# A mixture of experts on 16 slot tiles: the first product in three 64-channel blocks on the two row halves of the array

**Profile.** How to read it: one execution, slowest core, us unless ns; L and a number is a source line. 1 busy time by engine, 2 the same in 40 slices (tenths; PEclk the granted TensorE clock), 3 DMA queues, 4 the chain that set the end, 5 groups by cost and what they waited for, 6 DMA issues and landing times.

```text
span 188.5 us, 3187 instructions
## 1 busy us (share of the span) xinstructions
PE 168.2 (89%) x1072; PEld 146.6 (78%) x1072; DVE 94.4 (50%) x277; ACT 61.8 (33%) x147; POOL 103.0 (55%) x219
## 2 busy tenths in 40 slices
PE   7999998899996799237999799999999999999980
PEld 5777775468764587137989689999999999999960
DVE  1107999899878892685962022442222222201045
ACT  0354727675444364940021042222222222221000
POOL 1599966851004304107876788887888787322212
PEclk9999999999999999755899999999999999999998
DMA  5997059999999800001223820000000222001333
GB/s 183 321 395 304 0 156 273 276 283 286 286 265 308 314 13 5 0 2 56 83 83 85 287 63 3 0 0 5 0 0 24 75 73 66 21 27 32 83 141 97
DMA packets 13635, 23.44 MB, mean 124 GB/s; under 512 B 1788, under 2 KB 10001, under 8 KB 13491
## 3 DMA queue, kind: packets, MB, share of 16 engines
q1 hardware_dynamic: 10862, 18.68, 32.5%
q0 software_dynamic: 1248, 2.76, 4.1%
q10 hardware_dynamic: 1508, 1.80, 3.0%
HBM read 17.92 MB, written 5.31 MB: 123 GB/s over the span
## 4 chain that ended last, share of the span: by engine, by line
PE 68%; DVE 11%; POOL 7%; DMA 6%; issue 4%; ACT 2%; DVEq 0%; ACTq 0%; POOLq 0%
PE ps L1177 20%; PE ps L1190 15%; PE ps L1051 7%; DVE conv L746 6%; PE ps L986 6%; POOL slot_rows L483 5%; PE ps L1112 2%; PE ps L974 2%; PE ps L965 2%; PE ps L994 2%; PE ps L1113 2%; DMA diag_s<-slot_results 2%; DMA arena<-slot_rows 2%; PE ps L995 1%; DMA slot_rows<-sent,slots 1%
## 5 line engine op out<-in xcount | busy, mean ns | idle before, releaser
L1177 PE MATMUL ps<-conv 128*128 128x128 f32 x384 | 45.8, 276 | 1.4 <-ACT conv L663 1.4
L1177 PEld LDWEIGHTS ps<-conv 128*128 128x128 f32 x384 | 44.9, 192 | 2.1 <-ACT conv L663 2.1
L746 DVE SCALAR_TENSOR_TENSOR conv<-conv,vecs 128x240 f32<-128x240 f32 (+1 forms) x94 | 36.8, 449 | 7.5 <-ACT conv L553 7.0
L1190 PE MATMUL ps<-w_s,conv 128*128 x192 | 33.5, 326 | 0.0
L932 DVE COPY arena<-ps 128x192 f32<-128x192 f32 x16 | 5.7, 358 | 51.4 <-PE ps L1190 51.4
L1190 PEld LDWEIGHTS ps<-w_s,conv 128*128 128x128 f32 x192 | 30.9, 190 | 0.0
L663 ACT COPY conv<-ps 128x256 f32<-128x256 f32 x16 | 6.0, 373 | 64.9 <-PE ps L1168 51.4
L491 POOL DMA_INDIRECT slot_results<-arena,home x16 | 17.7, 1109 | 15.1 <-DVE arena L932 12.1
L986 PE MATMUL ps<-arena 128*128 128x288 f32 x72 | 17.6, 406 | 0.0
L483 POOL DMA_INDIRECT slot_rows<-sent,slots x10 | 11.8, 1184 | 10.4 <-DVE slots L856 7.6
L986 PEld LDWEIGHTS ps<-arena 128*128 128x128 f32 x72 | 13.7, 190 | 3.7
(11 more groups left out here) (230 smaller groups left out, 253.6 us busy)
## 6 DMA issues: line engine op xcount, KB each, us to landing
w_s<-in_w SPq DMA_DIRECT2D x8, 576.0 KB, 14.2
w_s<-in_w SPq DMA_DIRECT2D x8, 384.0 KB
slot_rows<-zero SPq DMA_DIRECT2D x1, 2048.0 KB, 23.2
arena<-in_x SPq DMA_DIRECT2D x4, 432.0 KB, 9.5
w_s<-in_w SPq DMA_DIRECT2D x8, 192.0 KB
pw_s<-in_pw SPq DMA_DIRECT2D x1, 1152.0 KB, 11.5
arena<-slot_rows SPq DMA_DIRECT2D x1, 1024.0 KB, 6.5
route_s<-in_route SPq DMA_DIRECT2D x1, 579.5 KB, 11.2
```

The source lines that it names most:

```text
L746: ins = nc.vector.scalar_tensor_tensor(out=o, in0=a, scalar=w, in1=o, op0=ALU.mult, op1=ALU.add)
L1177: last = mm(p1_ps[i % 2][:, c * P:(c + 1) * P], w1_cur[:, i % 2, k * F + c * P:k * F + (c + 1) * P], xs[:, i % 2, k * P:(k + 1) * P], star ...
L1190: last = mm(y_ps[i % 2], hT[:, i % 2, k * P:(k + 1) * P], w2_flat[:, bass.ds(expert * (FK * D) + k * D, D)], start=(k == 0), stop=(k == FK ...
```

**Old kernel.**

| What | us |
| --- | --- |
| median of 3 runs | 189.84 (189.61 to 190.26) |
| the profiled execution, its own time | 190.31 |
| its span in the profile | 188.5 |
| PE busy | 168.2 (89%) |
| DVE busy | 94.4 (50%) |
| ACT busy | 61.8 (33%) |
| POOL busy | 103.0 (55%) |
| L1177, first product, PE busy, x384 | 45.8 |
| L1190, second product, PE busy, x192 | 33.5 |

**Computes.**

```python
topv, topi = jax.lax.top_k(probs, K)                  # K = 2 of E = 8
topv = topv / jnp.sum(topv, axis=-1, keepdims=True)
comb = jnp.sum(topv[..., None] * jax.nn.one_hot(topi, E, dtype=x.dtype), axis=2)
h = jax.nn.gelu(jnp.einsum('bnd,edf->bnef', x, w1) + b1)   # D = 192 -> F = 768
y = jnp.einsum('bnef,efd->bned', h, w2) + b2               # F = 768 -> D = 192
ffn_out = jnp.einsum('bne,bned->bnd', comb, y)
return ffn_out + bk_scale * spec_out
```

**Patch.** The first product takes the 192 channels as three blocks of 64. Two output blocks of 128 hidden channels are made side by side, one from partitions 0 to 63 and one from 64 to 127, each into a PSUM bank of its own; so there are 18 products over 64 rows for each tile instead of 12 over 128. To have each block of channels on both halves, the transposes (or the one-hot products) turn channels 0 to 127 and 64 to 191, and ScalarE makes three copies instead of one. The weights are laid out for this on the host, the bias stands beside them as six columns, and the Gelu is six instructions with a bias instead of one. The weight ring's slot comes free with the Gelu and no longer with the product. The loads of the first weights are one per expert; the memset of the zero rows, which the loads waited for, is gone. Of the 12 half-height products of the warm-up 4 stay.

```diff
+W1C = 3 * (F // 2) + FK
-        w1_s = sb("w1_s", [P, E, 2, F])
+        w1_s = sb("w1_s", [P, E, W1C])
-        p1_ps = (psf[:, 0:F], psf[:, 2 * 512:2 * 512 + F])
+        p1_ps = [[ps[:, 2 * r + h, 0:F // 2] for h in range(2)] for r in range(2)]
...
-            sp.wait_ge(w1_zero, 1)
             for e in range(E):
-                sp.dma_start(w1_s[:, e, 0, :], w1[e, 0:P, :]).then_inc(d_w1, 16)
-                sp.dma_start(w1_s[LO, e, 1, :], w1[e, P:D, :]).then_inc(d_w1, 16)
+                sp.dma_start(w1_s[:, e, :], w1[:, e, :]).then_inc(d_w1, 16)
                 sp.dma_start(w2_s[:, e, :, :], w2[e]).then_inc(d_w2, 16)
-            sp.dma_start(w1_s[DB:DB + 1, :, 1, :], b1).then_inc(d_w1, 16)
...
-            nc.gpsimd.memset(w1_s[HI, :, 1, :], 0.0).then_inc(w1_zero, 1)
...
-                nc.scalar.copy(xs[:, i % 2, :], xg_ps).then_inc(xs_rdy, 1)
+                nc.scalar.copy(xs[:, i % 2, 0:2 * P], xg_ps).then_inc(xs_rdy, 1)
+                nc.scalar.copy(xs[LO, i % 2, 2 * P:], xg_ps[HI, P:]).then_inc(xs_rdy, 1)
+                nc.scalar.copy(xs[HI, i % 2, 2 * P:], xg_ps[LO, 0:P]).then_inc(xs_rdy, 1)
...
-                nc.scalar.activation(hT[:, i % 2, :], p1_ps[i % 2], ACT.Gelu_apprx_tanh).then_inc(hT_rdy, 1)
+                for c in range(FK):
+                    nc.scalar.activation(hT[:, i % 2, c * P:(c + 1) * P],
+                                         p1_ps[i % 2][c % 2][:, c // 2 * P:(c // 2 + 1) * P], ACT.Gelu_apprx_tanh,
+                                         bias=w1_cur[:, i % 2, W1C - FK + c:W1C - FK + c + 1]).then_inc(hT_rdy, 1)
...
                 if i >= 2:
-                    dve.wait_ge(p1_mm, i - 1)
+                    dve.wait_ge(hT_rdy, FK * (i - 1))
                 nc.vector.tensor_copy(w1_cur[:, i % 2, :],
-                                      w1_flat[:, bass.ds(expert * (2 * F), 2 * F)]).then_inc(w1_cur_rdy, 1)
+                                      w1_flat[:, bass.ds(expert * W1C, W1C)]).then_inc(w1_cur_rdy, 1)
...
-            for k in range(6):
+            for k in range(2):
                 for b, r in enumerate((LO, HI)):
                     mm(ps[:, b, 0:P], zero[r, 0:P], zero[r, 0:P], start=True, stop=True)
...
-                nc.tensor.transpose(xg_ps[:, P:], xg[:, i, P:], id_s[:]).then_inc(xg_mm, 1)
+                nc.tensor.transpose(xg_ps[:, P:], xg[:, i, DB:D], id_s[:]).then_inc(xg_mm, 1)

             def first_product(i):
-                pe.wait_ge(xs_rdy, i + 1)
+                pe.wait_ge(xs_rdy, 3 * (i + 1))
                 pe.wait_ge(w1_cur_rdy, i + 1)
                 if i >= 2:
-                    pe.wait_ge(hT_rdy, i - 1)
-                for c in range(FK):
-                    for k in range(2):
-                        last = mm(p1_ps[i % 2][:, c * P:(c + 1) * P],
-                                  w1_cur[:, i % 2, k * F + c * P:k * F + (c + 1) * P],
-                                  xs[:, i % 2, k * P:(k + 1) * P], start=(k == 0), stop=(k == 1))
+                    pe.wait_ge(hT_rdy, FK * (i - 1))
+                for c in range(FK // 2):
+                    for k in range(3):
+                        for h, r in enumerate((LO, HI)):
+                            last = mm(p1_ps[i % 2][h][:, c * P:(c + 1) * P],
+                                      w1_cur[r, i % 2, (3 * c + k) * P:(3 * c + k + 1) * P],
+                                      xs[r, i % 2, k * P:(k + 1) * P], start=(k == 0), stop=(k == 2))
                 last.then_inc(p1_mm, 1)
...
-                pe.wait_ge(hT_rdy, i + 1)
+                pe.wait_ge(hT_rdy, FK * (i + 1))
...
+    w1 = t["f_w1"].reshape(E, 3, DB, FK // 2, 2, P).transpose(4, 2, 0, 3, 1, 5)
+    w1 = np.concatenate([w1[0], w1[1][:, :, :, [1, 2, 0]]]).reshape(P, E, 3 * (F // 2))
+    w1 = np.concatenate([w1, t["f_b1"].reshape(E, FK, P).transpose(2, 0, 1)], 2)
```

More of the change, by code:

```diff
@@ L66, with tower @@
 NROUTE = R_POW + S
-def tower(nc, x, vec, rows, had, w1t, plw, pw, projw, cls, ident, layout, route, w1, b1, w2, b2, outw, xd, yd, out):
+def tower(nc, x, vec, rows, had, w1t, plw, pw, projw, cls, ident, layout, route, w1, w2, b2, outw, xd, yd, out):
     with ExitStack() as ctx:
@@ L155, in tower @@
         vt = sb("vt", [P, NT, P // HB])
-        w1_s = sb("w1_s", [P, E, 2, F])
-        w1_flat = w1_s[:].rearrange("p e t f -> p (e t f)")
+        w1_s = sb("w1_s", [P, E, W1C])
+        w1_flat = w1_s[:].rearrange("p e f -> p (e f)")
         w2_s = sb("w2_s", [P, E, FK, D])
@@ L164, in tower @@
         hT = convf[:, 0:2 * F].rearrange("p (r f) -> p r f", r=2)
-        w1_cur = convf[:, 2 * F + 2 * XW:6 * F + 2 * XW].rearrange("p (r f) -> p r f", r=2)
-        xs = convf[:, 2 * F:2 * F + 2 * XW].rearrange("p (r c) -> p r c", r=2)
+        xs = convf[:, 2 * F:2 * F + 6 * P].rearrange("p (r c) -> p r c", r=2)
+        w1_cur = convf[:, 2 * F + 6 * P:2 * F + 6 * P + 2 * W1C].rearrange("p (r f) -> p r f", r=2)
         yg = diag_s[:, 0:NT * 2 * D].rearrange("p (t w d) -> p t w d", t=NT, w=2)
@@ L238, in tower @@
         tri_rdy = sem("tri_rdy")
-        w1_zero = sem("w1_zero")
         pick_rdy = sem("pick_rdy")
@@ L419, in _ @@
             nc.gpsimd.memset(xf[HI, 1, :], 0.0).then_inc(padded, 1)
-            nc.gpsimd.memset(w1_s[HI, :, 1, :], 0.0).then_inc(w1_zero, 1)
             pool.wait_ge(padded, 3)
-            pool.wait_ge(w1_zero, 1)
             pool.wait_ge(d_rows, 16)
@@ L871, in _ @@
             nc.vector.tensor_copy(tile_e[:], word_f[:]).then_inc(tile_e_rdy, 1)
-            dve.wait_ge(d_w1, 16 * (2 * E + 1))
+            dve.wait_ge(d_w1, 16 * E)
             dve.wait_ge(tile_e_rdy, 1)
@@ L1142, in pick_rows @@
                 if i:
-                    pe.wait_ge(xs_rdy, i)
+                    pe.wait_ge(xs_rdy, 3 * i)
                 for c in range(2):
                     for t in range(NT):
-                        last = mm(xg_ps[:, c * P:(c + 1) * P], ht[:, t, c * P:(c + 1) * P], oh[:, i, t, :],
+                        last = mm(xg_ps[:, c * P:(c + 1) * P], ht[:, t, c * DB:c * DB + P], oh[:, i, t, :],
                                   start=(t == 0), stop=(t == NT - 1))
@@ L1329 @@
         "cls": t["cls"].reshape(1, D), "ident": ident, "layout": layout, "route": route,
-        "w1": t["f_w1"], "b1": t["f_b1"].reshape(1, E, F), "w2": t["f_w2"].reshape(E, FK, P, D).transpose(0, 2, 1, 3), "b2": t["f_b2"],
+        "w1": w1, "w2": t["f_w2"].reshape(E, FK, P, D).transpose(0, 2, 1, 3), "b2": t["f_b2"],
         "outw": t["f_out_w"],
```

**After the run.** The kernel now needs 2.0% less time.

The kernel after took 186.30 us (median of ten runs, 185.42 to 186.76), the kernel before 189.82: a ratio of 0.9803, interval 0.9781 to 0.9825. That is 3.5 us less.

What follows compares the result with a forecast made beforehand. The prediction took TensorE, which never stops from tile 2 on, as the bound. From 189.8 us it took 4.9 for the pairs, added 1.4 given back and took 1.0 for the start: 185.3 us, range 181.3 to 188.6.

Steps and rivals of the forecast that it cites:

- The pace of the pairs: First product of each tile: 36 half-height passes, each pair costing one full pass, 18 x 0.112 = 2.01 us, 0.67 less.
- the cost of the switch: Entering and leaving the split form around each tile's first product: 0.16 us going in and 0.16 coming out.
- The term for the start: Start of the chain: eight warm-up products dropped leave up to 1.4 us; counted 1.0 us saved, if the image had landed.
- What ScalarE's added work gives back: Waits for copies at tiles 2 and 3, about 0.5 us each, and Gelus at the end, some 0.4: 1.4 us lost.
- the 14 tiles of the forecast: Tiles where the change can earn, the two before them being hidden behind the slot rows' scatter and reload: 4.9 us saved.
- the term for the pairs: First product on 14 tiles: 2.33 us against 2.68, 0.35 saved a tile, 4.9 us in all.
- The strongest way to slower: First product: pairs overlap only to 87 ns a pass, 0.77 us more a tile, about 201 us; slower given 0.08.

**Why the prediction was right, and where a step missed.**

**The main cause.** The gain comes from neighbouring products on different row halves running at once. A pass is one matmul instruction of the profile, half of an fp32 product of the program. The same products ordered so that neighbours share a half took 220.0 us, not 186.3, with 105 ns a pass and not 57 (some 7 us of that time lie ahead of the steady tiles, where the granted clock of that run was 0.50 for 17 us); full-height products in their place, 24 passes a tile and not 36, with everything else of the change kept, took 191.7. So the pairs are worth about 5.9 us (0.0313 of 189.8), and the rest of the change costs about 2.2 (0.0116 of 189.2). The net is 3.5 us by the medians, 189.82 to 186.30, and 3.7 by the ratio. Neighbours on one half also share a PSUM bank; a change of bank alone brings nothing, as full-height passes stay 111 to 112 ns apart across one. Whether two halves would overlap into one bank was not tried.

The Trainium skill, TensorEngine Tiling (Array Packing), section Overview, puts the speed-up for a contraction of at most 64 rows at up to 2x; here it is 105 / 57 = 1.84 on the mean of a first product. From start to start it is 2: on one half a pass starts every 112 ns, and so does a pair on the two.

**The pace of the pairs, and the cost of the switch: right.** The warm-up of the kernel before (24 half-height passes in 2.08 us) was read as pairs that run at once, seen through an engine not yet at speed. The trace bears that out: in it a pair starts every 0.21 us up to 5.9 us of the span and every 0.11 us from 6.1 on, although the granted clock of the profile reads 1.00 in all of it. The column halves (products that fill one half of the array's columns, 0.64 us where full overlap makes 0.48) gave 0.16 us for each change of form. The sum was a saving of 0.35 us a tile; measured is 0.32 (2.90 to 2.58 for first product and transposes; the tile, as a mean of eleven, 4.85 to 4.53). The change of form costs 0.20 us going in (the first product takes 2.21 on the chain and 18 x 0.112 make 2.01), where a wait of 0.23 us stands ahead of the first weight load, and 0.15 coming out, until the second product starts (transposes 0.37 where they took 0.22): 0.35 together, where 0.32 was charged.

The same page, section Tiling Modes, says that a change of tiling mode drains the engine. These two gaps agree; they are there in the steady tiles of the kernel after and absent when the products are full height.

**The term for the start: wrong.** The prediction counted 1.0 us for eight warm-up products dropped, on the condition that the image had landed. In the profiled execution it had not. PE waited 0.6 us for the Haar stage's weights and 1.2 for the image there; with the long warm-up put back the kernel took 186.21 us, no difference that the times can tell. In five other traces with the short warm-up the embedding began at 10.45 to 10.90 us, and at 10.96 with the long one, so the term is 0.5 at the most where it starts. The chain of before showed TensorE busy from 1.2 us on without a gap, and that says when the work was done, not when its data could have let it start.

**What ScalarE's added work gives back: the sum near, two of its parts wrong.** Predicted were 1.4 us: 0.5 more at each of two tile starts, 2 and 3, and 0.4 at the end. With one copy for each tile in place of three the kernel took 183.93 us, 1.7 less by the ratios. Each wait grew as forecast, by 0.53 us (1.03, and 0.5 with one copy); but there are three of them, tile 1 among them. The prediction took tiles 0 and 1 to be hidden behind the slot rows; with two more copies on their path they are not. The six Gelus were charged at 0.377 us each, 2.2 together, from a row's mean, which is 0.3 over the second product's 1.95 and was called 0.4; they start every 0.25 us and take 1.66. They cost 0.16 to 0.18 us ahead of the last second product, where one Gelu costs nothing, and one Gelu in place of six changed no time (183.94).

**Where the 4.0 us of the two profiled spans lie** (188.5 and 184.5):

| Stretch | before | after | difference |
| --- | --- | --- | --- |
| start to first scatter of token rows | 85.28 | 86.04 | +0.8 |
| first scatter to first transpose of tile 2 | 19.14 | 17.94 | -1.2 |
| from there to the second product of tile 2 | 7.69 | 7.74 | +0.05 |
| 12 tiles, up to the last two second products | 57.96 | 53.99 | -4.0 |
| the last two second products | 3.94 | 4.29 | +0.35 |
| the rest | 14.49 | 14.50 | 0 |

The first line is the spread between executions: the six variants start their scatter between 84.6 and 85.5 us, and in this execution the image came late. The third to fifth are the 14 tiles of the forecast. In the third, two first products are 0.66 shorter each (2.94 to 2.28), two waits 0.57 longer, and the transposes after them 0.15 longer. So the pairs earn 12 x 0.32 + 2 x 0.51 = 4.9 us on these tiles, what was forecast; waits and Gelus take 1.3 back. In the run with full-height products TensorE's work on tiles 0 and 1 is on the path too, which is why the pairs are worth 5.9 there.

The second line was in no term of the prediction. 0.66 us of it is the wait for the slot rows, which is gone: the first of them landed 17.67 us after the first scatter (at 103.71) and not 19.10 (at 104.38). Only 0.34 of that is a reload that began sooner. The rest is its own time, and no run shows why it fell (reloads of one tile's rows, kernel before and then the kernel after: KB, median us from issue to landing):

```profile
arena<-slot_rows SPq DMA_DIRECT2D x2, 128.0 KB, 3.1
```

```profile
arena<-slot_rows SPq DMA_DIRECT2D x2, 128.0 KB, 2.1
```

The other 0.5 is TensorE's own way to tile 2. Some 0.3 of it is that the first product of tile 0 began 5.74 us after the first scatter and not 6.06, and this changes from one execution to the next: it was 5.46 with the loads of the experts' weights held back and 6.28 with the long warm-up. The pairs save 1.3 us on tiles 0 and 1, but the longer copies and the changes of form take most of it back.

So the time came within 1.0 us of the 185.3 forecast because a gain of 1.0 that did not come was in part made up by one that nobody had counted. That part is luck; the term for the pairs is not.

**The strongest way to slower** was that pairs overlap only as far as the average of the warm-up, 87 ns a pass. They overlap fully at 57 ns once the engine is at speed.

**What to carry to other kernels.**

A contraction of 192 rows costs TensorE two full passes; as three blocks of 64 on the two row halves it costs one and a half, provided that consecutive products alternate between the halves (105 ns a pass where they did not, 57 where they did), and about 0.35 us for each time that the array changes form and back. Before such a change is made, count what must be on both halves: the extra copies cost nothing in this steady loop, where ScalarE was idle, and were paid in full, 0.53 us each time, wherever TensorE started a tile with nothing else to do. A chain without gaps at the start of a kernel does not show that a load was early.

**What the runs showed of the hardware that was not expected.**

**GpSimd's scatters became shorter with VectorE's weight copies, or so their times suggest.** Scatters of the token rows on GpSimd (start us, us), kernel before and then the kernel after:

```profile
92.29 1.73 POOL L483 DMA_INDIRECT slot_rows<-sent,slots  x1 [0.30 <-issue]
94.32 1.00 POOL L483 DMA_INDIRECT slot_rows<-sent,slots  x1 [0.30 <-issue]
95.62 1.77 POOL L483 DMA_INDIRECT slot_rows<-sent,slots  x1 [0.30 <-issue]
```

```profile
92.86 1.46 POOL L478 DMA_INDIRECT slot_rows<-sent,slots  x1 [0.31 <-issue]
94.62 1.09 POOL L478 DMA_INDIRECT slot_rows<-sent,slots  x1 [0.30 <-issue]
96.02 0.96 POOL L478 DMA_INDIRECT slot_rows<-sent,slots  x1 [0.30 <-issue]
```

The long ones of before, 1.73 and 1.77 us, overlap VectorE's copies of 1,536 columns, 0.95 us each, that began at 92.12 and 96.32. After, the copy has 1,158 columns (778 ns, not 970), and the third one starts at 99.45, since its ring slot is now freed by the Gelu and no longer by the product; the eighth scatter is back at 0.96. Ten scatters with their gaps took 14.57 us before and 13.40 after, and 13.48 in the run with full-height products. With one copy and one Gelu for each tile the third weight copy comes sooner and meets the ninth scatter, which takes 1.41 us there and 0.94 in the kernel after:

```profile
96.83 1.41 POOL L478 DMA_INDIRECT slot_rows<-sent,slots  x1 [0.30 <-issue]
...
97.37 0.77 DVE L878 COPY conv<-w_s 128x1158 f32 x1 [1.02 <-ACT conv L664]
```

That the copy is the reason is read from the times at which they coincide; it was not tried alone. And of the 1.17 us only 0.34 reached the reload of the slot rows: GpSimd waited 2.32 us for the scattered rows to land after the last scatter, and 1.48 before.

The Trainium skill, SBUF — State Buffer, section "SBUF: two separate sides", describes this: descriptors of a GpSimd DMA can't be written while a VectorE fp32 copy from SBUF to SBUF holds the port pair that the two engines share. The 1.77 and 0.96 us agree.

**A half-height pass is not cheaper than a full one.** Both start 112 ns apart for the same 128 columns at a granted clock of 1.00, as long as neighbours share the half.
